# One transfer for k and matrix of a head, head 0's k alone in front, and tile 2's terms all summed by transposes on TensorE

### What does this kernel compute?

```python
# attention: k = v = ctx, q = layernorm(x)
kv = einsum('bhil,bhjl->bijhl', k_, v_)            # products of channel pairs, per head
y = irfft(rfft(kv, 2L) * rfft(ssm_kernel, 2L))[..., :L]   # causal convolution with the head's taps
out = y + kv * D                                   # D: one skip factor per head
out = einsum('bijhl,bhil->bjhl', out, q_)
x = x + out
# ffn, weights (w - 128) * scale, hidden size 704
h = layernorm(x)
x = x + qlinear(silu(qlinear(h, gate)) * qlinear(h, up), down)
```

### What was edited?

It does five things. Heads 0 to 7 get one host-prepared array `heads` in which a head's k and its spread-out 128 x 256 matrix lie side by side in each partition, so that the matrices are no longer read as overlapping rows of `taps`; head 0's k comes first, alone, and the 16 skip factors lie behind it, in place of a small transfer of ScalarE's. The rows of x are laid out so that a partition's tiles are contiguous. SyncE no longer waits for `direct_loaded` between issues. `UNMERGED` goes from 2 to 3: tile 2's eight slots are turned by TensorE (16 transposes in place of 8), and its merges on GpSimd and VectorE go. The lists of all engines are reordered.

```diff
-UNMERGED = 2
+UNMERGED = 3
+K_COLS = HALVES * EXT * B          # 192
+HEAD_COLS = K_COLS + L
+def k_begin(n):
+    return n * HEAD_COLS + (H if n else 0)
+def matrix_begin(n):
+    return k_begin(n) + K_COLS + (0 if n else H)
...
 sync:
+            def load_heads(begin, end, done):
+                sp.dma_start(heads_sb[:, begin:end], heads[:, begin:end]).then_inc(done, 16)
-            load_direct(0, 1, direct_loaded[0])
-            load_k(0, 1, k_loaded[0])
-            load_k(1, 2, k_loaded[1])
-            load_direct(1, 2, direct_loaded[1])
+            load_heads(0, K_COLS, first_k_loaded)
+            load_heads(K_COLS, k_begin(1), heads_loaded[0])
+            load_heads(k_begin(1), k_begin(2), heads_loaded[1])
             load_x(1, 2, x_loaded[1])
-            load_k(2, 4, k_loaded[2])
-            load_direct(2, 4, direct_loaded[2])
+            load_heads(k_begin(2), k_begin(4), heads_loaded[2])
             load_x(2, 4, x_loaded[2])
-            load_k(4, 8, k_loaded[3])
-            sp.wait_ge(direct_loaded[1], 16)
-            load_direct(4, 6, direct_loaded[3])
-            load_direct(6, 8, direct_loaded[4])
-            sp.wait_ge(direct_loaded[2], 16)
-            load_k(8, 12, k_loaded[4])
+            load_heads(k_begin(4), k_begin(6), heads_loaded[3])
+            load_heads(k_begin(6), k_begin(8), heads_loaded[4])
+            load_k(8, 12, k_loaded[0])
             load_x(4, TILES, x_loaded[3])
...
 gpsimd:
-            pool.wait_ge(k_loaded[2], 16)
+            pool.wait_ge(heads_loaded[2], 16)
             pairs(2, 0, 1)
...
             pairs(9, 0, 2)
-            merge_front(nc.gpsimd, 2)
-            root_q(4)
+            root_q(5)
             root_f(0)
...
 scalar:
-            act.dma_start(skip_all[:, :], ...).then_inc(skip_loaded, 16)
-            act.dma_start(x_sb[:, 0, :], x[0:P, :]).then_inc(x_loaded[0], 16)
+            act.dma_start(x_sb[:, 0, :], x[:, 0, :]).then_inc(x_loaded[0], 16)
...
             evict_q(3)
-            act.wait_ge(k_loaded[5], 16)
-            squares(12)
-            convert_up()
-            norm_q(4)
+            wrap(2)
+            squares(11)
             norm_f(0)
...
 vector:
-            dve.wait_ge(k_loaded[0], 16)
+            dve.wait_ge(first_k_loaded, 16)
             all_products(0, 0, 1)
-            dve.wait_ge(anti_ready, 1)
-            dve.wait_ge(skip_loaded, 16)
-            dve.wait_ge(direct_loaded[0], 16)
-            direct(0)
             all_products(0, 1, 2)
             dve.wait_ge(x_loaded[0], 16)
             stats_of_q(0)
             moments_of_q(0)
-            dve.wait_ge(k_loaded[1], 16)
+            dve.wait_ge(anti_ready, 1)
+            dve.wait_ge(heads_loaded[0], 16)
+            direct(0)
+            variance_of_q(0)
+            dve.wait_ge(heads_loaded[1], 16)
             all_products(1, 0, 1)
...
-            merge_back(dve, 2)
...
 tensor (last block):
             downs_last(3, 0)
+            downs_last(3, 1)
             downs_last(4, 0)
             downs_last(5, 0)
-            downs_last(3, 1)
             downs_last(4, 1)
             downs_last(5, 1)
...
 host:
-    rows = ....transpose(1, 3, 0, 2, 4).reshape(TILES * P, L)
+    rows = ....transpose(3, 0, 2, 1, 4).reshape(P, TILES, L)
+    spread = taps[:DIRECT, 1 + np.arange(P)[:, None] + np.arange(L)[None, :]].transpose(1, 0, 2)
+    heads = np.concatenate([k[:, :DIRECT], spread], axis=2).reshape(P, DIRECT * HEAD_COLS)
+    heads = np.concatenate([heads[:, :K_COLS], np.broadcast_to(skips.reshape(1, H), (P, H)), heads[:, K_COLS:]], axis=1)
```

More of the change, by code:

```diff
@@ L71, in up_lanes, with build @@
     return slice(0, P) if t < FULL else slice(TAIL, P)
-def build(nc, x, ctx_ext, taps, skip, wg_t, s_gate, wu_t, s_up, wd_t, s_down, taps_pad, out):
+def build(nc, x, heads, ctx_ext, taps, skip, wg_t, s_gate, wu_t, s_up, wd_t, s_down, taps_pad, out):
     with ExitStack() as ctx:
@@ L193, in wait, with k_of, toeplitz_of @@
                 eng.wait_ge(semaphore, count)
+        def k_of(n, half):
+            if n < DIRECT:
+                return view(heads_sb[:, :], k_begin(n) + half * EXT * B, [[1, EXT * B]])
+            return k_ext[:, n - DIRECT, half * EXT * B:(half + 1) * EXT * B]
+        def toeplitz_of(n):
+            if n < DIRECT:
+                return heads_sb[:, matrix_begin(n):matrix_begin(n) + L]
+            return toeplitz[:, n - DIRECT, :]
         def chunk(i, t):
@@ L300, in _ @@
         def _(sp):
-            def load_direct(first, last, done):
-                src = bass.AP(taps.tensor, first * (P + L) + 1, [[1, P], [P + L, last - first], [1, L]])
-                sp.dma_start(toeplitz[:, first:last, :], src).then_inc(done, 16)
+            def load_heads(begin, end, done):
+                sp.dma_start(heads_sb[:, begin:end], heads[:, begin:end]).then_inc(done, 16)
             def load_toeplitz(first, last, done):
                 src = bass.AP(taps_pad.tensor, first * (P + L) + 1, [[1, P], [P + L, last - first], [1, L]])
-                sp.dma_start(toeplitz[:, first:last, :], src).then_inc(done, 16)
+                sp.dma_start(toeplitz[:, first - DIRECT:last - DIRECT, :], src).then_inc(done, 16)
             def load_k(first, last, done):
-                sp.dma_start(k_ext[:, first:last], ctx_ext[:, first:last]).then_inc(done, 16)
+                first, last = first - DIRECT, last - DIRECT
+                sp.dma_start(k_ext[:, first:last, :], ctx_ext[:, first:last, :]).then_inc(done, 16)
             def load_x(first, last, done):
-                sp.dma_start(x_sb[:, first:last, :],
-                             x[first * P:last * P, :].rearrange("(t p) l -> p t l", p=P)).then_inc(done, 16)
+                sp.dma_start(x_sb[:, first:last, :], x[:, first:last, :]).then_inc(done, 16)
             def store(i, r):
@@ L373, in pairs @@
             def pairs(n, first, last):
-                k = k_ext[:, n, first:last, :]
+                k = k_of(n, first)
                 halves = last - first
@@ L403, in _ @@
             pairs(3, 0, 1)
+            root_q(2)
             pairs(3, 1, 2)
-            pool.wait_ge(k_loaded[3], 16)
+            pool.wait_ge(heads_loaded[3], 16)
             pairs(4, 0, 2)
-            root_q(2)
             root_q(3)
             pairs(5, 0, 2)
+            pool.wait_ge(heads_loaded[4], 16)
             pairs(6, 0, 2)
+            root_q(4)
             pairs(7, 0, 2)
-            pool.wait_ge(k_loaded[4], 16)
+            pool.wait_ge(k_loaded[0], 16)
             pairs(8, 0, 2)
             pairs(9, 0, 2)
-            merge_front(nc.gpsimd, 2)
-            root_q(4)
+            root_q(5)
             root_f(0)
-            root_q(5)
             pairs(10, 0, 2)
+            pairs(11, 0, 2)
             root_f(1)
-            pairs(11, 0, 2)
+            pool.wait_ge(k_loaded[1], 16)
+            pairs(12, 0, 2)
+            merge_front(nc.gpsimd, 3)
             root_q(6)
-            merge_front(nc.gpsimd, 3)
-            pool.wait_ge(k_loaded[5], 16)
-            pairs(12, 0, 2)
+            pairs(13, 0, 2)
+            root_q(7)
             root_f(2)
-            pairs(13, 0, 2)
             merge_front(nc.gpsimd, 4)
@@ L430, in _ @@
             root_f(3)
-            root_q(7)
+            pairs(14, 0, 2)
+            merge_front(nc.gpsimd, 5)
             low(0, 1)
             low(0, 2)
-            pairs(14, 0, 2)
             low(0, 3)
-            merge_front(nc.gpsimd, 5)
             low(0, 4)
@@ L447, in _ @@
             root_f(6)
+            low(1, 4)
             add(0, 0)
[L449 removed]
             root_f(7)
@@ L453, in _ @@
             low(2, 1)
+            low(2, 2)
+            low(2, 3)
             add(1, 0)
-            low(2, 2)
+            low(2, 4)
             add(1, 1)
-            low(2, 3)
-            low(2, 4)
             low(3, 0)
@@ L549, in _ @@
             evict_q(1)
-            act.wait_ge(k_loaded[4], 16)
+            norm_q(2)
+            evict_q(2)
+            wrap(0)
+            act.wait_ge(k_loaded[0], 16)
             squares(8)
-            norm_q(2)
-            wrap(0)
-            evict_q(2)
             squares(9)
+            squares(10)
+            norm_q(3)
             wrap(1)
-            norm_q(3)
-            squares(10)
             convert_gate()
+            norm_q(4)
+            convert_up()
+            evict_q(3)
+            wrap(2)
             squares(11)
-            wrap(2)
-            evict_q(3)
-            act.wait_ge(k_loaded[5], 16)
-            squares(12)
-            convert_up()
-            norm_q(4)
             norm_f(0)
             evict_q(4)
-            squares(13)
-            squares(14)
+            act.wait_ge(k_loaded[1], 16)
+            squares(12)
+            norm_q(5)
             high_f(0)
@@ L581, in _ @@
             hidden_high(0, 0)
-            squares(15)
[L583 to L592, removed]
+            squares(13)
+            norm_q(6)
+            evict_q(5)
+            gate(0, 2)
```

(100 more changed lines are left out.)

119 lines of the change are left out of this document (60 added, 59 removed).

### What does the profiler show before the change?

One profiled execution on the slowest core, in us unless ns is written; L12 is line 12 of the kernel. 1 busy time (PEld: TensorE's weight loads), 2 busy tenths in 40 slices (PEclk: granted clock), 3 DMA queues, 4 the chain that ended last, 5 costly groups with the idle time before them and its releaser, 6 DMA issues.

```text
span 76.8 us, 1495 instructions
## 1 busy us (share of the span) xinstructions
PE 70.6 (92%) x469; PEld 56.7 (74%) x469; DVE 64.0 (83%) x191; ACT 46.7 (61%) x115; POOL 55.2 (72%) x73
## 2 busy tenths in 40 slices
PE   4969988999999999999999999999999999999920
PEld 3635546588788677787887798988897989999810
DVE  0049499999999989899999999999999993786760
ACT  0600465455759967976868468746767798766400
POOL 5003989599999899099899949459627899939230
PEclk9999999999999999999999999999999999999998
DMA  0598999899999100000000000000000222200404
GB/s 7 123 241 224 371 328 308 267 358 405 386 361 293 59 0 0 0 0 4 4 0 9 0 0 0 0 0 0 0 9 4 68 68 68 68 9 0 137 0 137
DMA packets 7304, 8.29 MB, mean 108 GB/s; under 512 B 992, under 2 KB 6400, under 8 KB 7296
## 3 DMA queue, kind: packets, MB, share of 16 engines
q1 hardware_dynamic: 6912, 8.00, 32.5%
q10 hardware_dynamic: 384, 0.19, 0.9%
HBM read 7.12 MB, written 1.07 MB: 107 GB/s over the span
## 4 chain that ended last, share of the span: by engine, by line
PE 31%; DVE 28%; DMA 22%; ACT 6%; SPq 5%; issue 3%; ACTq 2%; POOL 0%; DVEq 0%
PE conv L1010 14%; DMA k_ext<-ctx_ext 10%; PE down L1029 7%; DMA taps_pad<-taps_sb 6%; DMA skip_sb<-skip 5%; DVE terms L718 5%; DVE hidden L733 5%; DVE terms L721 4%; DVE terms L290 2%; PE conv L977 2%; PE conv L988 2%; PE conv L986 2%; DVE x_sb L682 2%; ACT wgu L516 2%; PE turn L1029 2%
## 5 line engine op out<-in xcount | busy, mean ns | idle before, releaser
L1010 PE MATMUL conv<-f_parts,wgu 128*128 128x256 f16 x176 | 21.6, 273 | 0.2
L1010 PEld LDWEIGHTS conv<-f_parts,wgu 128*128 128x128 f16 x176 | 16.7, 98 | 3.5 <-DVE hidden L733 0.8
L376 POOL TENSOR_TENSOR products<-k_ext 128x512 f32<-128x512 f32 (+1 forms) x16 | 18.0, 1144 | 0.0
L508 ACT ACTIVATE gate_act<-conv,sg_sb 128x256 f32<-128x256 f32 (+1 forms) x24 | 11.2, 471 | 4.7 <-PE conv L1010 4.0
L733 DVE SCALAR_TENSOR_TENSOR hidden<-conv,su_sb,gate_act 128x256 f32<-128x256 f32 (+1 forms) x24 | 11.4, 480 | 3.1 <-ACT gate_act L508 2.7
L258 POOL TENSOR_TENSOR h_lo<-hidden,h_hi 128x256 fp32r<-128x256 f32 x18 | 12.8, 727 | 1.4 <-ACT h_hi L513 1.3
L977 PE MATMUL conv<-products,toeplitz 128*128 128x288 f32 x32 | 10.8, 419 | 0.9 <-DVE products L657 0.6
L365 POOL TENSOR_TENSOR rstd_f<-variance_f,minus_half 128x1 f32<-128x1 f32 x8 | 5.4, 672 | 7.8 <-DVE variance_f L694 7.8
L718 DVE TENSOR_TENSOR terms<-conv,q_ext 128x512 f32<-128x512 f32 x16 | 10.9, 682 | 0.0
L986 PE MATMUL conv<-products,toeplitz 128*128 128x288 f32 x32 | 10.6, 413 | 0.0
L988 PE MATMUL conv<-products,toeplitz 128*128 128x288 f32 x32 | 10.4, 406 | 0.0
(11 more groups left out here) (64 smaller groups left out, 121.5 us busy)
## 6 DMA issues: line engine op xcount, KB each, us to landing
k_ext<-ctx_ext SPq DMA_DIRECT2D x3, 384.0 KB, 6.6
toeplitz<-taps_pad SPq DMA_DIRECT2D x2, 512.0 KB, 7.8
out<-x_sb SPq DMA_DIRECT2D x8, 128.0 KB, 1.7
toeplitz<-taps SPq DMA_DIRECT2D x3, 256.0 KB, 5.3
wg_int<-wg_t SPq DMA_DIRECT2D x1, 704.0 KB, 8.0
wu_int<-wu_t SPq DMA_DIRECT2D x1, 704.0 KB, 9.3
wd_int<-wd_t SPq DMA_DIRECT2D x1, 640.0 KB, 8.5
x_sb<-x SPq DMA_DIRECT2D x1, 512.0 KB, 6.1
```

The source lines that it names most:

```text
L376: nc.gpsimd.tensor_tensor(view(products[:, n:n + 1], first * MADE + GROUP, [[MADE, halves], [GROUP, 4], [1, GROUP]]), view(k, 0, [[EXT * B ...
L508: nc.scalar.activation(gate_act[up_lanes(t), i % 2, t, :], gate_of(i, t), ACT.Silu, scale=sg_sb[gate_lanes(t), t:t + 1]).then_inc(gate_act ...
L1010: done = nc.tensor.matmul(bank_of(i, t)[:, n, :], wgu[:, c, column:column + P], f_parts[:, i % 2, part, c, :], start=(c == 0 and part == 0 ...
```

### How long did it take before?

| | |
|---|---|
| time, median of 2 runs | 79.01 us (78.94 to 79.08) |
| the profiled execution's own time | 78.63 us |
| its span | 76.8 us |
| PE busy | 70.6 us (92%), x469 |
| DVE busy | 64.0 us (83%), x191 |
| POOL busy | 55.2 us (72%), x73 |
| ACT busy | 46.7 us (61%), x115 |
| POOL TENSOR_TENSOR terms<-terms (L274, first merge of the front slots) | mean 1375 ns, x6 |
| DVE terms (L282, first merge of the back slots), in the chain of waits | 0.60 us |
| PE waits: for DVE zeros, for ACT q_rows, for DVE products, for DVE terms | 1.1, 0.7, 0.6, 0.3 us |
| x_sb<-x, k_ext<-ctx_ext (2 transfers of 96 KB), toeplitz<-taps (2 of 128 KB), issue to landing | 3.9 to 6.1, 3.7, 4.1 us |

### Faster or slower?

Run time went up by 0.85%.

The kernel after takes 79.40 us (median of 41 runs, 78.65 to 80.96) against 78.74 us for the kernel before (40 runs, 77.98 to 79.49): the ratio is 1.0085 with a 95% interval of 1.0062 to 1.0108, so it is 0.7 us slower where 0.5 us less was forecast. The profiled execution took 79.05 us with a span of 77.3 us, against 78.63 and 76.8.

What follows compares the result with a forecast made beforehand. The prediction took TensorE, busy for 70.6 of 76.8 us, to bound the kernel. Its terms, +0.9 - 0.4 - 0.6 - 0.2 - 0.2 = -0.5 us, gave 78.5 us, range 77.4 to 79.5.

Steps and rivals of the forecast that it cites:

- transposes: Tile 2's sum on TensorE: 16 in place of 8, from 1.04 to 1.94 us, adding 0.9 us where TensorE has no gaps.
- earlier start: Head 0's k, now SyncE's first issue instead of its second, lets VectorE and TensorE begin sooner: 0.4 us less.
- idle time of the opening: TensorE idles 1.14 us between 5 and 14 us; faster loads and earlier GpSimd pairs were to remove 0.6 us.
- tail: End of the kernel: two matmuls of the other half fill TensorE's 0.22 us wait for h_lo, 0.2 us less.
- short waits: TensorE's brief stops near 25 and 32 us: perhaps 0.2 us less.
- strongest way to the other side: Heads 2 and 3's combined transfer lands late, GpSimd's pairs start late, the opening gives nothing back: 79.7 us.

### Why was the prediction wrong?

The forecast was 78.5 us, 0.5 us less; measured was a ratio of 1.0085, 0.7 us more. The sum was +0.9 (transposes) - 0.4 (earlier start) - 0.6 (idle time of the opening) - 0.2 (tail) - 0.2 (short waits) us. The measured 79.40 us lies at the upper end of the stated range of 77.4 to 79.5, with the direction wrong.

**The main cause of the measured outcome is the eight added transposes of tile 2's sum.** They cost 0.87 us of TensorE's time (in the kernel before, eight take from 23.23 to 24.10 us; in the kernel after, sixteen take from 24.75 to 26.50), and hardly anything behind them in the new order gives it back. With eight of the sixteen left out and nothing else changed, the kernel after fell from a ratio of 1.0085 to 0.996 (0.988 to 1.004), and its span from 77.3 to 76.6 us; with the transposes added alone to the kernel before, and the merges dropped for them, that one rose to 1.0103 (1.0023 to 1.0182). The traces say the same where they are read from the start of tile 0's sum to the end of the span, which leaves out an opening that differs from execution to execution: 60.9 us in the kernel before, 61.5 in the kernel after, 60.8 in the kernel after with eight transposes left out, 61.4 in the kernel before with the transposes added. This term of the sum was right, though its reason, no gaps in that stretch, held for the new order only: in the old one TensorE waited 0.33 us for q rows behind tile 2's sum, and that wait swallowed 0.4 of the 0.87 us when the transposes were added there. The merges that were dropped for it freed 1.3 us of GpSimd and 0.6 us of VectorE, and TensorE was not waiting for them.

**The step that failed is the opening: 1.0 us was to come from it, and 0.06 had come when tile 0's sum began, 0.28 when tile 1's did.** Nor was this the bad luck of one execution. Three more traces have the same lists up to there, and tile 0's sum begins at 15.81, 16.01 and 16.57 us in them, against 15.87 in the kernel before.

The earlier start, 0.4 us in the sum, came and did not last. Head 0's k is the first transfer, VectorE starts at 4.11 us in place of 4.81 and TensorE at 4.94 in place of 5.36. But head 0's second pair of matmuls needs its matrix with the skip factor in it. That matrix now comes behind k, and VectorE adds the factor at 5.47 us in place of 5.22, so that the second pair starts at 5.97 against 6.02:

```profile
5.47 0.35 DVE L667 SCALAR_TENSOR_TENSOR heads_sb<-anti,heads_sb 128x128 f32<-128x128 f32 x1
```

The other 0.6 us was reasoned from faster loads: these were to take away TensorE's idle time. The loads are faster (261 against 218 GB/s from 5 to 8 us), yet TensorE idles 1.22 us from 5 to 14 us, as before (1.14). An idle time ends with the last thing that it waits for, and in the kernel after that came late twice, at head 2 and at the q rows of tile 1.

At head 2 it was the transfer. Heads 2 and 3, k and matrices, are one transfer of 448 KB, and nothing of it is used before all has landed. These rows of the kernel after, from its timeline, show it:

```profile
8.81 0.92 DVE L667 SCALAR_TENSOR_TENSOR heads_sb<-anti,heads_sb 128x128 f32<-128x128 f32 x1 [1.30 <-DMA heads_sb<-heads]
8.85 0.73 POOL L391 TENSOR_TENSOR products<-heads_sb 128x256 f32<-128x256 f32 x1 [2.15 <-DMA heads_sb<-heads]
```

In the kernel before, the k of heads 2 and 3 came alone and GpSimd was at work on it at 8.01 us; now it idles 2.15 us and starts at 8.85. TensorE reaches head 2 with a lead of 0.59 us (its turn of the first q rows starts at 8.47 in place of 9.06) and then waits 0.78 us for these products. This is what the prediction named as its strongest way to the other side, with 79.7 us, and in this trace it came. But it is not what kept the opening from gaining. In the four other traces with this transfer TensorE waited 0.35 us, 0.17 us and twice next to nothing ahead of head 2 and began it at 9.15, 8.61, 8.49 and 8.61 us, up to 0.96 ahead of the 9.45 of the kernel before; yet tile 0's sum began at 16.57, 16.01, 15.81 and 15.47. That the time came out near the 79.7 us is in part luck.

In those four the lead went at the turn of tile 1's q rows. All five traces wait there, 0.24 us in the kernel after and 0.76, 0.82, 0.99 and 1.02 us in the others, and the turn begins at 11.84 and at 11.88, 11.40, 11.34 and 11.61 us, against 11.50 in the kernel before. The last of these is the kernel after without VectorE's operation that adds head 3's skip factor, which would come later than these rows:

```profile
8.61 0.75 PE L989 MATMUL conv<-products,heads_sb 128*128 128x288 f32 x2
...
9.57 0.43 DVE L679 BATCH_NORM_STATS2 stats_q<-x_sb 128x6 f32<-128x256 f32 x1 [0.81 <-DMA x_sb<-x]
...
10.75 0.31 ACT L483 ACTIVATE products<-heads_sb 128x128 f32<-128x128 f32 x1 [1.40 <-DMA heads_sb<-heads]
10.97 0.58 ACT L489 ACTIVATE q_rows<-x_sb,shift_q,rstd_q 128x256 f32<-128x256 f32 x1
...
11.61 0.44 PE L943 MATMUL down<-ident,q_rows 128*128 128x128 f32 x2 [1.02 <-ACT q_rows L489]
```

The new lists put two landings ahead of these rows. In VectorE's list the shift of tile 1 stands behind the statistics of tile 2, for which VectorE waits 0.81 us until x has landed; in ScalarE's list the scaling of tile 1's rows stands behind a product of head 4, for which ScalarE waits 1.40 us until the transfer of heads 4 and 5 has landed. In the kernel before, ScalarE scales these rows at 10.85 us; with the new lists it does at 10.70 to 11.24. Which of the two landings bounds it was not isolated. Behind that turn, in three of the traces, VectorE's operation on head 3's matrix met GpSimd's products, took 0.88 to 1.34 us in place of 0.34, and made TensorE wait 0.27 to 0.72 us more; with this operation left out, tile 0's sum began 0.4 us ahead of the kernel before, but the kernel was not clearly faster (ratio 1.0071, 0.9997 to 1.0145).

**The tail: a wait of 0.22 us was filled, and the end did not move.** The prediction took TensorE's last matmul for the path that sets the end. TensorE's last matmul did come 0.23 us sooner behind the last gates (73.46 - 69.44 = 4.02 us, against 73.27 - 69.02 = 4.25). But the two last stores are issued in order, and the last one waits for the issue of the one ahead of it, which waits for GpSimd's addition. In the kernel after:

```profile
73.42 0.42 DVE L765 TENSOR_TENSOR ffn_out<-down,sd_sb 128x256 f32<-128x256 f32 x1 [0.47 <-PE down L1042]
73.93 0.72 POOL L317 TENSOR_TENSOR x_sb<-x_sb,ffn_out 128x256 f32<-128x256 f32 x1 [2.08 <-DVE ffn_out L765]
74.25 0.42 DVE L317 TENSOR_TENSOR x_sb<-x_sb,turn 128x256 f32<-128x256 f32 x1
74.68 0.81 SPq L340 DMA_DIRECT2D out<-x_sb  x2
```

GpSimd's addition ends at 74.65 and the two stores are issued from 74.68 on; VectorE's addition, the one that the filled wait brought forward, ends at 74.67 and its store has to wait for the first issue, about 0.4 us. The first scaling, which starts this path, comes 3.98 us behind the last gates, against 3.99 in the kernel before (73.01 - 69.02). With the old order of these matmuls put back, the stretch from the last gates to the end took 7.8 us, against 7.9 with the new, both to 0.1 us.

**The short waits: forecast 0.2 us, and here the new orders both cost and gained.** Ahead of tile 2's sum they cost: TensorE now turns the q rows of tile 4 before that sum and stands still for 0.5 us (22.44 + 0.49 to 23.43), because ScalarE converts weights (1.38 and 1.47 us) before it empties the buffer that this turn writes. That is 0.2 us more than the gap of 0.33 us at the same turn before. From the first gates to the last block they gain: 32.97 us (64.28 - 31.31) against 33.35 (63.86 - 30.51), 0.38 us.

The ledger of the profiled executions is then -0.06 (to tile 0's sum) + 0.87 (to head 8; 0.87 of transposes, and 0.22 won ahead of tile 1's sum against 0.22 lost around the turn) - 0.01 - 0.38 (from the first gates to the last block) + 0.08 (tail) = +0.5 us, which is the difference of the spans, 77.3 - 76.8.

**Keeping the merges would not have saved the loss, as the new lists stand.** With the two merges put back into the new order, TensorE's list got 0.87 us shorter and the kernel no faster (ratio 1.0124, 1.0064 to 1.0185): GpSimd's merge of 1.28 us stood ahead of two reciprocal roots, VectorE waited 0.74 us for these, and TensorE for VectorE. So VectorE and GpSimd bound the middle as soon as the merges are theirs. The transposes are the cost in the kernel as it is, and trading them back needs a place for the merges that the roots don't wait behind.

### What carries over to other kernels?

Work moved onto the engine whose row is full costs what it takes, less only the waits that stand behind it anyway; look for who waits for the freed engines before counting them. An idle time of the opening is not a sum that faster loads pay back: list everything that each wait ends with, by the lists of all engines, and see what is the next to land late once the first is early. Where transfers are joined, price the first consumer of the joined one, and read its landing from several executions: here its first user started between 7.6 and 8.9 us in five traces. Filling an idle slot gains only if the work brought forward is on the path to the last store, so follow that path back from the store's issue, not from the last matmul.

### What did the runs show of the hardware that was not expected?

**VectorE held up by GpSimd.** VectorE's operation that adds the skip factor (two inputs from SBUF) takes 0.34 us by itself. Where it starts while GpSimd multiplies, it ends about 0.15 us behind GpSimd's current instruction, whatever that takes. Head 3's operation met by GpSimd's products of heads 3 and 4, in the run with the merges put back:

```profile
12.29 1.34 DVE L668 SCALAR_TENSOR_TENSOR heads_sb<-anti,heads_sb 128x128 f32<-128x128 f32 x1
...
11.50 1.97 POOL L391 TENSOR_TENSOR products<-heads_sb 128x256 f32<-128x256 f32 x2
```

The ends are 13.63 against 13.47 us. In the run with the tail's old order the same operation took 1.14 us and the ends are 13.07 against 12.92. On head 2's matrix it took 0.92 us in the kernel after and ended at 9.73 us, against 8.85 + 0.73 = 9.58 for GpSimd's product, although its record starts 0.04 us ahead of GpSimd's; in the kernel before it took 0.35 and 0.34 us for heads 2 and 3, where it began only at 9.34, when GpSimd's products were nearly done. The Trainium skill, page "SBUF — State Buffer", section "Who interferes with whom", says that a VectorE instruction with two SBUF inputs contends with a GpSimd instruction that reads SBUF, and that the pair of ports that the two share is an exclusive lock. The ends agree with that. In the trace it does not show as a wait but as a long instruction.

**TensorE at half its rate where the granted clock shows 1.00.** TensorE runs 17 filling matmuls (256 columns, fp16) from 1.05 us on. They start 0.21 us apart, while the gates' matmuls of the same size start 0.11 us apart (16 in 1.74 us from 30.51 in the kernel before), so they run at half the rate. How long this lasts differs between traces. In the profiled execution of the kernel before with the transposes added, the fill took 3.81 us, and the first pairs of matmuls of head 0 started about 0.96 us apart, twice the 0.49 us of the rows behind them:

```profile
1.05 3.81 PE L1047 MATMUL turn<-zeros 128*128 128x256 f16 x17 [1.05 <-DVE zeros L750]
...
6.76 1.17 PE L984 MATMUL conv<-products,toeplitz 128*128 128x288 f32 x2
7.72 1.17 PE L986 MATMUL conv<-products,toeplitz 128*128 128x288 f32 x2
```

In the kernel before, the fill took 3.69 us and head 0's pairs ran at the full rate:

```profile
1.05 3.69 PE L1049 MATMUL turn<-zeros 128*128 128x256 f16 x17 [1.05 <-DVE zeros L751]
```

In the kernel after, the fill took 3.81 us and only head 0's first matmul was slow (0.82 us in place of 0.41). Half the rate is that of the 1.2 GHz level, although the column of the granted clock shows 1.00 for all of these stretches. TensorE had waited 0.78 us ahead of head 0 in the slow case and 0.62 in the kernel before; whether that made the difference is not shown. Tile 0's sum started at 17.25 us in the slow case, against 15.87 in the kernel before, which is why its stages were compared from that sum on.
